# The attention mask as an integer product on GpSimd for half of the key tiles, instead of a matmul into the transposed scores

### What does this kernel compute?

```python
# first stage
x = layernorm(x + gcn(x, adj, w_gcn, b_gcn))
# attention
attn = einsum('bhnd,bhmd->bhnm', q, k) * scale
attn = where(adj[None, None] == 0, -inf, attn)
attn = softmax(attn, axis=-1)
o = einsum('bhnm,bhmd->bhnd', attn, v).transpose(0, 2, 1, 3).reshape(b, n, d)
o = o @ w_proj + b_proj
x = layernorm(x + o + (layernorm(o) * gamma + beta))
```

### What was edited?

For key tiles m = 0 and 1 the mask matmul is left out, and the score matmul starts and ends the sum alone. ScalarE exponentiates the unmasked scores. GpSimd then multiplies the unit's two heads in place, their bits taken as int32, with a tile that holds 1 where the adjacency is not zero and 0 elsewhere (a set-up instruction on VectorE makes it from the transposed adjacency). `weigh` of these key tiles waits for GpSimd's semaphore in place of ScalarE's. Tiles m = 2 and 3 keep the matmul.

```diff
         negmask = sb("negmask", [P, T, N], bf16)
-        negmask_t = sb("negmask_t", [P, T, N], bf16)
+        keep_t = sb("keep_t", [P, T // 2, N], i32)
+        negmask_t = sb("negmask_t", [P, T // 2, N], bf16)
...
-                        nc.tensor.matmul(ps[:, bank, :], ident_b[:, :], negmask_t[:, m, :], start=True, stop=False)
+                        if m >= T // 2:
+                            nc.tensor.matmul(ps[:, bank, :], ident_b[:, :], negmask_t[:, m - T // 2, :], start=True, stop=False)
                         if u % (2 * T) == 0 and n == 0:
                             pe.wait_ge(c_loaded[g], upto(32, b, 32))
                         nc.tensor.matmul(ps[:, bank, :], k_stack[parity(b)][0:KC, h, m * P:(m + 1) * P],
-                                         q_stack[parity(b)][0:KC, h, :], start=False, stop=True).then_inc(st_made, 1)
+                                         q_stack[parity(b)][0:KC, h, :], start=m < T // 2, stop=True).then_inc(st_made, 1)
...
-                    pe.wait_ge(p_exp, upto(2 * UNITS, b, 2 * (g * 2 * T + 2 * m + 2)))
+                    if m < T // 2:
+                        pe.wait_ge(p_masked, upto(UNITS // 2, b, g * T + 2 * m + 2))
+                    else:
+                        pe.wait_ge(p_exp, upto(2 * UNITS, b, 2 * (g * 2 * T + 2 * m + 2)))
...
-            nc.vector.tensor_scalar(negmask_t[:, :, :], ps[:, 0:4, :], 0.0, NEG, ALU.is_equal, ALU.mult)
+            nc.vector.tensor_scalar(keep_t[:, :, :], ps[:, 0:T // 2, :], 0.0, None, ALU.not_equal)
+            nc.vector.tensor_scalar(negmask_t[:, :, :], ps[:, T // 2:T, :], 0.0, NEG, ALU.is_equal, ALU.mult)
...
+            def mask(b, u):
+
+                m = u // 2 % T
+                if live(b) and m < T // 2:
+                    pool.wait_ge(p_exp, upto(2 * UNITS, b, 2 * u + 2))
+                    tile = pt[:, u % PT_RING, :, :].bitcast(i32)
+                    nc.gpsimd.tensor_tensor(tile, tile, keep_t[:, m:m + 1, :].to_broadcast([P, 2, N]),
+                                            ALU.mult).then_inc(p_masked, 1)
+
...
             def step(i):
                 for s in range(SLOTS):
+                    mask(*unit_of_slot(i, s))
                     if s in (10, 12):
                         add_beta(i, s // 2 - 5)
```

More of the change, by code:

```diff
@@ L6, in gcn_attention_resnorm_kernel @@
 def gcn_attention_resnorm_kernel(nc: bass.Bass, x, adj, w_gcn, b_gcn, w_qkv, w_proj, b_proj, ln_gamma, ln_beta, out):
-    f32, f32r, bf16 = mybir.dt.float32, mybir.dt.float32r, mybir.dt.bfloat16
+    f32, f32r, bf16, i32 = mybir.dt.float32, mybir.dt.float32r, mybir.dt.bfloat16, mybir.dt.int32
     ALU, ACT, AX = mybir.AluOpType, mybir.ActivationFunctionType, mybir.AxisListType
@@ L163, in gcn_attention_resnorm_kernel @@
             sem(n) for n in ("row_max", "c_step", "c_rows_set", "ln1_step", "y_set", "ln2_step", "res_set"))
-        yb_set = sem("yb_set")
+        yb_set, p_masked = sem("yb_set"), sem("p_masked")
         block = ctx.enter_context(nc.Block())
```

### What does the profiler show before the change?

One profiled execution on the slowest core, in us unless ns is written; L12 is line 12 of the kernel. 1 busy time (PEld: TensorE's weight loads), 2 busy tenths in 40 slices (PEclk: granted clock), 3 DMA queues, 4 the chain that ended last, 5 costly groups with the idle time before them and its releaser, 6 DMA issues.

```text
span 1065.0 us, 17969 instructions
## 1 busy us (share of the span) xinstructions
PE 933.0 (88%) x4928; PEld 579.0 (54%) x4928; DVE 735.3 (69%) x2332; ACT 783.3 (74%) x1933; POOL 56.9 (5%) x53
## 2 busy tenths in 40 slices
PE   2667898989898999999899899999899899988883
PEld 2554555656565655656565565656565565645441
DVE  7327574677677787777677776767777777767756
ACT  2115787878788786878788787878778687878982
POOL 5100000000000000000000000000000000000000
PEclk8788999999999999999999999999999999998997
DMA  3093726164454526245453616345442634545001
GB/s 116 30 119 53 97 41 89 23 84 67 70 90 67 65 61 85 58 62 88 70 81 58 83 40 88 63 70 89 69 62 58 82 61 60 81 59 81 2 22 40
DMA packets 48797, 71.40 MB, mean 67 GB/s; under 512 B 4992, under 2 KB 23360, under 8 KB 48704
## 3 DMA queue, kind: packets, MB, share of 16 engines
q1 hardware_dynamic: 48704, 70.47, 43.1%
HBM read 11.21 MB, written 8.39 MB: 18 GB/s over the span
## 4 chain that ended last, share of the span: by engine, by line
PE 50%; DVE 11%; DMA 11%; ACT 9%; issue 6%; SPq 2%; DVEq 0%; ACTq 0%
PE ps L294 13%; PE ps L460 8%; PE ps L325 7%; PE ps L444 6%; PE ps L424 6%; PE ps L447 6%; DMA q_stack<-stage_hi 6%; DMA k_stack<-stage_lo 5%; ACT neg_s L568 4%; DVE neg_s L742 4%; ACT pt L560 2%; DVE stage_lo L704 2%; SPq L263 2%; ACT stage_hi L526 2%; PE ps L397 1%
## 5 line engine op out<-in xcount | busy, mean ns | idle before, releaser
L742 DVE CUSTOM_DVE_ANT_0 neg_s<-ps,negmask 128x512 f32<-128x512 f32 x512 | 332.2, 686 | 120.5 <-issue 101.3
L568 ACT ACTIVATE neg_s<-neg_s,neg_max 128x512 f32<-128x512 f32 x512 | 368.6, 722 | 46.9 <-DVE neg_max L742 42.3
L447 PE MATMUL ps<-q_stack,k_stack 98*128 98x512 f32 x512 | 277.1, 596 | 0.0
L560 ACT ACTIVATE pt<-ps 128x512 f32<-128x512 f32 x512 | 274.9, 593 | 2.8 <-PE ps L447 2.8
L444 PE MATMUL ps<-negmask_t,ident_b 128*128 128x512 bf16 x512 | 203.8, 398 | 8.6 <-ACT pt L560 8.3
L424 PE MATMUL ps<-k_stack,q_stack 96*128 96x512 f32 x512 | 177.2, 416 | 7.6 <-DVE neg_max L742 5.0
L460 PE MATMUL ps<-pt,v 128*32 128x512 f32 x1024 | 136.2, 604 | 0.0
L704 DVE SCALAR_TENSOR_TENSOR stage_lo<-ps,stage_hi 128x512 fp32r<-128x512 f32 x64 | 44.3, 692 | 121.6 <-ACT stage_hi L526 121.5
L526 ACT ACTIVATE stage_hi<-ps 128x512 fp32r<-128x512 f32 x64 | 38.2, 597 | 121.5 <-DMA q_stack<-stage_hi 59.8
L424 PEld LDWEIGHTS ps<-k_stack,q_stack 96*128 96x128 f32 x512 | 99.7, 195 | 47.4 <-DVE neg_max L742 25.6
L444 PEld LDWEIGHTS ps<-negmask_t,ident_b 128*128 128x128 bf16 x512 | 50.3, 98 | 129.8 <-issue 85.9
(11 more groups left out here) (106 smaller groups left out, 1460.8 us busy)
## 6 DMA issues: line engine op xcount, KB each, us to landing
q_stack<-stage_hi SPq DMA_DIRECT2D x64, 256.0 KB, 6.9
k_stack<-stage_hi SPq DMA_DIRECT2D x64, 256.0 KB, 8.4
x_raw<-in_x SPq DMA_DIRECT2D x32, 256.0 KB, 2.7
q_stack<-stage_lo SPq DMA_DIRECT2D x32, 256.0 KB, 5.7
k_stack<-stage_lo SPq DMA_DIRECT2D x32, 256.0 KB, 10.6
out<-res SPq DMA_DIRECT2D x16, 512.0 KB, 3.2
pt<-in_adj SPq DMA_DIRECT2D x1, 1024.0 KB, 5.7
q_stack<-c_rows SPq DMA_DIRECT2D x64, 8.0 KB, 1.8
```

What stands on the lines that cost most here:

```text
L447: nc.tensor.matmul(ps[:, bank, :], k_stack[parity(b)][0:KC, h, m * P:(m + 1) * P], q_stack[parity(b)][0:KC, h, :], start=False, stop=True) ...
L560: nc.scalar.activation(pt[:, u % PT_RING, n, :], ps[:, st_bank(u, n)[0], :], ACT.Exp).then_inc(p_exp, 1)
L568: nc.scalar.activation(neg_s[:, k % MS_RING, :], neg_s[:, k % MS_RING, :], ACT.Exp, bias=neg_max[:, parity(b), col], scale=-1.0, accum_out ...
L742: nc.vector.tensor_tensor_reduce(out=neg_s[:, k % MS_RING, :], in0=ps[:, SA + (k if k < 4 else k + 1 if k < 20 else k + 2) % 2, :], in1=ne ...
```

### What were the times without the change?

| | |
|---|---|
| time, median of 3 | 1066.28 us (1064.65 to 1067.59) |
| profiled execution: time / span | 1066.81 us / 1065.0 us |
| TensorE matmuls busy | 933.0 us (88%), 4928 instructions |
| TensorE weight loads busy | 579.0 us (54%), 4928 instructions |
| ScalarE busy | 783.3 us (74%), 1933 instructions |
| VectorE busy | 735.3 us (69%), 2332 instructions |
| GpSimd busy | 56.9 us (5%), 53 instructions |
| mean granted TensorE clock | 0.957 of full speed |

### What happened to the run time?

The edit cost 1.0% of the run time.

The kernel after takes 1077.8 us (1074.51 to 1079.78), the kernel before 1066.9 us in the same comparison: ratio 1.0103 with a 95% interval of 1.0072 to 1.0134. It is slower by about 11 us, where 40 us less had been forecast.

What follows compares the result with a forecast made beforehand. TensorE was taken to set the pace where the change acts. Of 59 us of removed mask matmuls 40 were kept and nothing was added for the product: 1066 - 40 = 1026 us, range 1006 to 1055 us.

Steps and rivals of the forecast that it cites:

- 256 mask matmuls of 0.23 us are removed, 59 us of TensorE's time: TensorE, key tiles 0 and 1: dropping 256 of the 512 mask matmuls at 0.23 us each frees 59 us.
- two thirds, 40 us, reach the end: Whole kernel: about 40 of TensorE's 59 us shorten it; waits on the query stack's transfers take up part.
- the product takes an estimated 2.6 us and is hidden between exponential and weighing: GpSimd, 128 products of 128x1024: 2.6 us each, 330 us in all; TensorE hardly waits, one unit showing 6.9 us of room.
- The rival that was named: GpSimd product takes 5 us a unit, weighing is delayed 96 us in all, kernel about 1100 us; chance of slower 0.13.
- neither VectorE nor ScalarE gets new work in the loop: VectorE and ScalarE in the loop: the change gives them no new work, so no time was added for them.

### Why was the prediction wrong?

The main cause: the integer product on GpSimd stops VectorE. While it runs (2.39 us, 128 times), some VectorE instructions that keep to SBUF (the addition of epsilon, the steps of the norms' inverse root, the rounding of x) stand until it ends, even those of four elements per partition. VectorE's busy time rose by 107.4 us (735.3 to 842.7), and the row maxima behind the stopped instructions came late: TensorE's recorded waits for them are 35.5 us, against 18.3 without the product. With the product left out and the mask matmuls removed the kernel took 1042.7 us; with it, 1077.8 us. So the removal won 24.8 us, the product cost 35.1 us, and the change lost about 11 us. Without that cost the time would have been inside the forecast's range of 1006 to 1055 us.

- *That 256 mask matmuls of 0.23 us are removed, 59 us of TensorE's time.* The price was right: two heads' scores take 0.47 us without masks. *That two thirds, 40 us, reach the end* was too much: 24.8 us did. In the run with the removal alone TensorE's busy time fell by 41.4 us (933.0 to 891.6), and the time in which it isn't busy rose by 16.5 us (1065.0 - 933.0 = 132.0 to 1040.1 - 891.6 = 148.5).
- *That the product takes an estimated 2.6 us and is hidden between exponential and weighing.* This held: it took 2.39 us, and TensorE's waits for it sum up to 0.6 us. The rival that was named, a product of twice the addition's length that falls behind the weighing, did not come about; the kernel got slower in another way.
- *That neither VectorE nor ScalarE gets new work in the loop*, so that the product adds nothing to the time, is the step that failed: the term put at nothing measured 35.1 us. VectorE got no new work and still lost 107.4 us, for 72 of its instructions that began inside a product ended only with it. In the trace of the change an addition over 128x4 that took 170 ns before starts at 548.79 and ends at 550.70, 0.03 us behind the product that ran from 548.27 to 550.67; the row maxima, which read PSUM, kept their mean of 686 ns. The aggregation of the norms' statistics kept its 158 ns, though it keeps to SBUF. The Trainium skill describes such a stop in "SBUF — State Buffer", section "Who interferes with whom": a VectorE instruction with two SBUF inputs contends with a GpSimd instruction that reads SBUF, one in a 2-port mode with any, and the later one blocks until the first has finished. The trace agrees for the 128x4 step of the root, which has two SBUF inputs and took 2.28 us in place of 0.16. That the addition of epsilon and the rounding of x, with one input each, run in such a mode is not shown here.
- What shows that the stops are the cause: with the mask matmuls removed and a product of the same shape that nothing waited for, VectorE was at 843.8 us and the kernel took 1063.5 us, which is 20.8 of the product's 35.1 us. With no product at all but sums of the stops' length put into VectorE's queue at the same five places, the kernel took 1092.6 us, 49.9 us above the 1042.7 us without them, so VectorE's stops are enough for the whole loss, and more.
- The sum of the stops alone doesn't set the cost: 4.45 us of such sums at one place in each batch, 71.4 us in all, cost 77.1 us, while the change's shorter stops, 107.4 us in all, cost 35.1 us. Behind the long one the score matmul waits for the row maximum (2.40 us in one place), and TensorE's clock is at the lower of its two levels (1.2 GHz) for some microseconds after the wait, by an estimate up to 28 of the 77.1 us. Length and place changed together here, and the runs don't separate them; that VectorE's idle time takes up part of the short stops is likely and not shown.

What stays open: the product that nothing waited for cost 14 us less than the one that the weighing waits for, and the five inserted sums cost 14.8 us more than the change. TensorE's recorded waits for the product, 0.6 us, are too few for the first. Some stops fall elsewhere (where nothing waited, the last norm's final product was stopped, in the change the last step of its root), and the mean granted clock differs: 0.959 where nothing waited, 0.945 in the change, 0.930 with the sums. With the spans (1061.9, 1078.0 and 1090.8 us) that is an estimate of 87, 119 and 153 us at the lower level; half of each step, 16 and 17 us, is as large as the two differences. The runs don't tell what is cause here and what follows from TensorE's waits. For the 35.1 us itself the clock matters less: 0.949 over 1040.1 us without the product is 106 us at the lower level, so at most some 6 us.

### What carries over to other kernels?

An engine that looks idle may still share a path with a busy one: before work goes to GpSimd, list the VectorE instructions that will run beside it, and count each that keeps to SBUF as possibly as long as the GpSimd instruction (not all of them were: the norms' statistics went on undisturbed). Tiny instructions in an in-order queue matter as much as large ones, since all behind them wait too; here the loss came mainly from operations on four elements per partition and a rounding of 256. And price a removal and its substitute in separate runs: here -24.8 and +35.1 us hid behind a change of 11 us.

### What did the runs show of the hardware that was not expected?

- Cutting the GpSimd product into eight instructions of 0.47 us made it worse (1133.0 us in place of 1077.8): most stops became short, but one VectorE instruction in nearly every batch was not let in between pieces that follow each other closely, and waited 4.5 to 6.5 us until the last of them. Why this one and not the others was not found out.
- A pointer scalar in place of an immediate or a second tensor doesn't keep a VectorE instruction out of the way: the addition of epsilon in that form took 1162 ns on average beside the products, and the rounding of x 722 ns.
- An int32 product on GpSimd is no slower than a float32 addition by the element: 2.391 us for 1024 elements per partition against 1.290 us for 512.
- Instructions that keep to SBUF differ: 62 of the norms' statistics (128x256) and 107 of their aggregations began inside a product, and the longest took 0.43 and 0.19 us, while every addition of epsilon, step of the root and rounding of x that began inside one ended with it.
- A wait of TensorE can cost more than its length: after 2.40 us of it the granted clock was at 0.50 (1.2 GHz) for the stretch from 640 to 644 us.
